# Other positions for every step of the second stage of a two-stage transformer kernel, and 57 unread products in place of 78

### What is the reference?

```python
x = layernorm(x + gated_attention(x))          # stage 1
x = layernorm(x + ffn(x))                      # stage 2, of which:
#   h = rmsnorm(x, g1); q = h @ Wq; c = h @ Wdkv; k = c @ Wuk; v = c @ Wuv      (16 heads of 8)
#   a = softmax(causal(q @ k.T / sqrt(8))); x = x + (a @ v) @ Wo
#   t = rmsnorm(x, g2); logits = t @ gate_w; the two best of 8 experts, softmax over them
#   x = x + sum over experts e of combine[:, e] * (silu(t @ w1[e]) @ w2[e])     (128 -> 256 -> 128)
```

### What does the change do?

Only the tables change. Their effect on the program is in the order of steps on each engine and in the number of unread products; every other instruction is the same and there are as many of them. The file is one line shorter, so a line number of the changed kernel is one less than that of the same line before.

```diff
 NORMAL = {
-    "apply": 0, "deviations": 1.389, "variances": 1.949, "first root": 1.875, "offset": 3.03, "normalize": 3.201,
+    "apply": 0.006, "deviations": 0.338, "variances": 1.143, "first root": 1.766, "offset": 2.868,
+    "normalize": 3.809,
 }
...
 NORMAL_FROM = {
-    2: 2.1, 3: 11.147, 4: 23.015, 5: 51.986, 6: 57.92, 7: 95.104,
+    2: 2.748, 3: 11.969, 4: 22.954, 5: 51.019, 6: 57.813, 7: 92.278,
 }
...
 UNREAD_AT = [
-    -41.492, -38.321, -41.017, -33.363, -37.953, -34.766, -30.553, -28.318, -31.393, -29.084, -25.063, -21.858,
...
+    -33.991, -32.16, -28.904, -19.356, -7.869, -7.51, 0.169, 3.334, 0.778, 0.967, 1.503, 8.507, 15.245, 16.842,
...
```

More of the change, by code:

```diff
@@ L662 @@
 SELECT_AT = [
-    0.977, 5.007, 5.125, 5.47,
+    1.98, 4.906, 5.247, 5.621,
 ]
 VALUE_AT = [
-    4.002, 6.374, 7.5, 7.5,
+    3.633, 6.368, 7.21, 7.5,
 ]
 OF_GROUP = {
-    "shift": -4.217, "values": -9.721,
+    "shift": -4.206, "values": -8.94,
 }
 TURNED = {
-    "keys": -10.146, "queries": -13.164,
+    "keys": -9.987, "queries": -11.855,
 }
-TURN_PITCH = 2.52
+TURN_PITCH = 2.707
 OF_BATCH = {
[L682 to L688, removed]
+    ("next", 0): -37.083, ("nextT", 0): -30.746, ("raw", 0): -29.843, ("raw", 1): -29.646, ("raw", 2): -27.291,
+    ("store", 0): -25.063, ("stack", 0): -21.697, ("turn", 0): 8.238, ("turn", 1): 14.32, ("turn", 2): 23.497,
+    ("turn", 3): 26.693, ("attnT", 0): 29.735, ("project", 0): 30.414, ("statistics", 0): 30.971,
+    ("moments", 0): 31.338, ("root", 0): 31.533, ("scale", 0): 34.249, ("residuals", 0): 36.009,
+    ("tokensT", 0): 35.244, ("split", 0): 35.848, ("logits", 0): 36.707, ("rank", 0): 36.557,
+    ("compare", 0): 36.913, ("combine", 0): 40.32, ("norm", 0): 65.35, ("norm root", 0): 65.371,
+    ("result", 0): 67.549,
@@ L689 @@
 }
 OF_FIRST = {
-    ("qkv", 0): -29.891, ("parts", 0): -29.403, ("qkv", 1): -29.83, ("parts", 1): -29.069, ("qkv", 2): -27.331,
-    ("parts", 2): -26.974, ("qkv", 3): -26.689, ("parts", 3): -26.837,
+    ("qkv", 0): -30.169, ("parts", 0): -29.094, ("qkv", 1): -30.087, ("parts", 1): -27.625, ("qkv", 2): -27.803,
+    ("parts", 2): -27.458, ("qkv", 3): -26.372, ("parts", 3): -25.766,
 }
 OF_SECOND = {
-    ("next", 0): -29.18, ("nextT", 0): -23.318, ("raw", 0): -21.083, ("raw", 1): -20.032, ("raw", 2): -18.047,
@@ L700 @@
-    ("store", 0): -19.95, ("stack", 0): -16.709,
+    ("next", 0): -30.218, ("nextT", 0): -23.94, ("raw", 0): -21.191, ("raw", 1): -19.238, ("raw", 2): -18.432,
+    ("store", 0): -19.758, ("stack", 0): -17.091,
 }
 OF_LAST = {
-    ("turn", 0): 9.042, ("turn", 1): 14.383, ("turn", 2): 20.702, ("turn", 3): 28.26, ("attnT", 0): 29.887,
-    ("project", 0): 31.51, ("statistics", 0): 31.685, ("moments", 0): 31.855, ("root", 0): 31.991,
-    ("scale", 0): 33.417, ("residuals", 0): 31.772, ("tokensT", 0): 35.336, ("split", 0): 36.802,
@@ L708 @@
-    ("logits", 0): 37.423, ("rank", 0): 35.981, ("compare", 0): 36.715, ("combine", 0): 42.144,
-    ("norm", 0): 65.253, ("norm root", 0): 67.114, ("result", 0): 68.243,
+    ("turn", 0): 10.821, ("turn", 1): 17.154, ("turn", 2): 21.015, ("turn", 3): 28.513, ("attnT", 0): 29.326,
+    ("project", 0): 30.513, ("statistics", 0): 32.251, ("moments", 0): 30.364, ("root", 0): 32.532,
+    ("scale", 0): 34.31, ("residuals", 0): 30.741, ("tokensT", 0): 34.497, ("split", 0): 36.325,
+    ("logits", 0): 37.26, ("rank", 0): 36.738, ("compare", 0): 37.68, ("combine", 0): 42.469,
@@ L727 @@
 }
 OTHER_HALF = {
[L731 to L735, removed]
+    ("half parts", 0): -40.794, ("half parts", 1): -39.97, ("half parts", 2): -9.955, ("half parts", 3): -5.597,
@@ L736 @@
+    ("half parts", 4): -5.202, ("half parts", 5): -0.694, ("half scores", 0): 6.765, ("half scores", 1): 6.972,
+    ("half exponentials", 0): 8.856, ("half sums", 0): 9.148, ("half weights", 0): 9.401,
+    ("half turned", 0): 11.034, ("half turned", 1): 16.617, ("half outputs", 0): 17.956,
+    ("half outputs", 1): 19.634, ("half delta", 0): 20.321,
 }
 UNREAD_AT = [
[6 rows of a table removed]
-]
-OFFSET_EARLY = -8.226
-ROWS_FROM = -10.717
-ROWS_PITCH = 1.164
[5 rows of a table added]
+]
+OFFSET_EARLY = -6.602
+ROWS_FROM = -3.474
+ROWS_PITCH = 0.935
```

34 lines of the change are left out of this document (17 added, 17 removed), and 9 rows, old and new, of the table UNREAD_AT.

### What did one profiled run look like?

One profiled execution on the slowest core, in us unless ns is written; L12 is line 12 of the kernel. 1 busy time (PEld: TensorE's weight loads), 2 busy tenths in 40 slices (PEclk: granted clock), 3 DMA queues, 4 the chain that ended last, 5 costly groups with the idle time before them and its releaser, 6 DMA issues.

```text
span 648.0 us, 13739 instructions
## 1 busy us (share of the span) xinstructions
PE 609.5 (94%) x4724; PEld 395.5 (61%) x4745; DVE 481.5 (74%) x1797; ACT 406.1 (63%) x690; POOL 316.1 (49%) x382
## 2 busy tenths in 40 slices
PE   6999989899889999999999999999999999999896
PEld 3586644345446666566666566766666666666785
DVE  2657778857878887987898689878987888753455
ACT  2564546445646666676776576776766677776463
POOL 8030333311342555646654555566555555566763
PEclk8999979659979998999999799999999999999999
DMA  8701005102310240033103400340034000000000
GB/s 306 228 2 35 1 3 166 33 3 98 77 26 1 100 100 3 2 116 82 21 2 115 92 10 3 115 100 3 2 116 101 3 18 3 3 3 16 2 17 17
DMA packets 25271, 34.69 MB, mean 54 GB/s; under 512 B 7849, under 2 KB 14450, under 8 KB 24946
## 3 DMA queue, kind: packets, MB, share of 16 engines
q1 hardware_dynamic: 24450, 33.80, 18.3%
q10 hardware_dynamic: 752, 0.01, 0.1%
HBM read 20.17 MB, written 13.11 MB: 51 GB/s over the span
## 4 chain that ended last, share of the span: by engine, by line
PE 47%; DVE 6%; POOL 2%; ACT 2%; issue 1%; POOLq 0%; DVEq 0%; ACTq 0%
PE turn L1198 13%; PE turn L1190 10%; PE psV L1254 8%; PE psW L1242 6%; PE psS L1224 4%; DVE psS L1476 2%; PE turn L1160 1%; PE turn L1140 1%; DVE late L1541 1%; ACT prob L1383 1%; PE turn L1182 1%; PE turn L1171 1%; POOL late L1050 1%; POOL late L1052 1%; PE turn L1177 1%
## 5 line engine op out<-in xcount | busy, mean ns | idle before, releaser
L1476 DVE CUSTOM_DVE_ANT_0 psS<-psS,maskb 128x128 f32<-128x128 f32 (+1 forms) x498 | 232.0, 518 | 58.5 <-PE psS L1224 56.2
L1383 ACT ACTIVATE prob<-psW 128x1024 f32<-128x1024 f32 (+1 forms) x192 | 182.8, 952 | 79.1 <-PE psW L1242 78.3
L1037 POOL TENSOR_SCALAR_AFFINE_SELECT prob<-prob 128x512 f32<-128x512 f32 x128 | 80.3, 638 | 211.6 <-ACT prob L1383 201.4
L1198 PE MATMUL turn<-wexp,late 128*128 128x128 f32 x1016 | 128.9, 280 | 0.8 <-DVE late L1541 0.4
L1198 PEld LDWEIGHTS turn<-wexp,late 128*128 128x128 f32 x1016 | 119.3, 192 | 9.8 <-issue 5.7
L1224 PE MATMUL psS<-kT,qT 24*128 24x256 f32 (+1 forms) x498 | 112.6, 419 | 7.3 <-DVE top L1476 6.3
L1541 DVE SCALAR_TENSOR_TENSOR late<-late,turn 128x512 f32<-128x512 f32 x128 | 86.0, 684 | 42.3 <-ACT late L1340 42.0
L1242 PE MATMUL psW<-qT,kT 26*128 26x256 f32 (+2 forms) x512 | 95.4, 409 | 8.4 <-ACT prob L1383 6.8
L1340 ACT ACTIVATE late<-turn 128x512 f32<-128x512 f32 x128 | 76.6, 599 | 37.8 <-PE turn L1190 31.0
L1254 PE MATMUL psV<-prob,va 128*32 128x512 f32 (+3 forms) x1024 | 93.8, 463 | 1.0 <-DVE late L1449 0.8
L1242 PEld LDWEIGHTS psW<-qT,kT 26*128 26x128 f32 x512 | 44.8, 189 | 74.2 <-issue 43.6
(11 more groups left out here) (283 smaller groups left out, 772.2 us busy)
## 6 DMA issues: line engine op xcount, KB each, us to landing
kT<-stackk SPq DMA_DIRECT2D x28, 192.0 KB
qT<-stackq SPq DMA_DIRECT2D x28, 192.0 KB
qT<-shiftT SPq DMA_DIRECT2D x256, 2.0 KB
stackk<-ks SPq DMA_DIRECT2D x7, 512.0 KB, 3.2
stackq<-qs SPq DMA_DIRECT2D x7, 512.0 KB, 4.2
prob<-in_xT SPq DMA_DIRECT2D x4, 512.0 KB, 6.7
X<-in_x SPq DMA_DIRECT2D x1, 2048.0 KB, 16.7
out<-late SPq DMA_DIRECT2D x8, 256.0 KB, 2.4
```

Of the source, the lines that this page charges most:

```text
L1037: pool.affine_select(out=blk, in_=blk, compare_op=ALU.is_ge, fill=0.0, base=0, pattern=[[0, 4], [1, P]], channel_multiplier=-1).then_inc(s ...
L1198: last = mm(into[:, D * c:D * c + D], hid[:, n % 2, k, P * c:P * c + P], wexp2[:, n, k, :], start=(k == 0), stop=(k == 1))
L1383: A(into, src, ACT.Exp).then_inc(s["exp_ready"], 1)
L1476: last = V.tensor_tensor_reduce(at, at, maskb[:, T - P * (c + 1):T], 1.0, BIG, ALU.add, ALU.max, top[:, u % 2, c, 2 * p + j:2 * p + j + 1])
```

### How long did it take before?

| what | value |
|---|---|
| median of 3 runs | 646.39 us (645.78 to 647.63) |
| the profiled execution | 649.76 us |
| its span, first to last instruction | 648.0 us |
| mean granted TensorE clock in it | 0.951 of 2.4 GHz |
| TensorE busy | 609.5 us, 94% |
| VectorE busy | 481.5 us, 74% |
| ScalarE busy | 406.1 us, 63% |
| GpSimd busy | 316.1 us, 49% |

### What was expected?

TensorE, busy 94% of the span, was taken as the bound. Gains of 4.7 + 2.7 - 0.5 + 1.2 + 2.0 = 10.1 us, subtracted from the median of 646.39, gave 636.3 us, range 629.5 to 645.

### What happened to the run time?

Run time went down by 3.1%.

| | before | changed |
|---|---|---|
| first comparison | 646.09 us (644.45 to 647.63, 4 runs) | 626.25 us (623.01 to 629.65, 4 runs) |
| changed kernel run again, 6 runs | 645.92 us (17 runs) | 629.83 us (628.65 to 633.26) |

The ratios are 0.9694 [0.9634, 0.9754] and 0.9743 [0.9706, 0.9781]; the brackets are 95% intervals, and they overlap. The experiments ran in three groups on three chips (e1 to e4, e5 to e8, e9 to e12; e8 is the changed kernel run again), each beside the kernel before, whose median was 645.72, 645.92 and 645.89 us. That is close enough to compare medians across the groups. Sizes are taken against e8: 16.1 us gained, where 10.1 were forecast. Executions over 1.5% above the fastest of their kernel (3 of the 12 of e1, and 2 of the 12 of e3, its profiled one among them) are left out of the medians.

A forecast was written before the change was run, and what follows sets the result against it.

The forecast's parts named there:

- 21 products fewer: Unread products, 19 of them ahead of the first hidden unit: dropping them wins 2.0 us, as most stand where TensorE waits.
- Batch 2: Weights (2,8) to (2,10): earlier variances and offset end ScalarE's idle time at normalize of batch 5, winning 2.7 us.
- my chain: Batch 2: GpSimd's late root of batch 5 delays VectorE's offset, then ScalarE's normalize and oT, for which TensorE's turn waits.
- Batch 4: Weights (4,2) to (4,4): spreading VectorE's deviations and variances behind different maxima wins 4.7 us, lower bound 1.35.
- New crowding: VectorE behind maximum (2,20): 1.4 us more work there loses 0.5 us, bounds 0 and 1.4 plus a clock fall (3.0).
- The sign of being wrong that was named: Near weight (2,10): new waits of TensorE for a maximum would show the forecast wrong.
- Tail: Last batch: split (7,0) ahead of the logits' vector rows removes TensorE's 1.25 us wait, winning 1.2 us.
- Edits costed at nothing: Add 5 later on GpSimd, weight and score pairs, DMA order: no cost, as GpSimd has 25 us idle per batch.
- Rival 3: Attention-only part, 60 to 192 us: fewer products let the clock fall, 3.0 us per 6.8 at half clock, slower; chance 0.12.

The follow-up runs named there:

- e1: The kernel before, its order kept, with the changed kernel's 57 unread products: 646.72 us, ratio 0.9989.
- e4: The changed kernel without any unread product in the second stage: 629.51 us, ratio 0.9753.
- e5: The kernel before without any unread product in the second stage: 645.51 us, ratio 0.9979.
- e8: The changed kernel run again, nothing altered, beside the kernel before: 629.83 us, ratio 0.9743.
- e9: The changed kernel with hidden (7,3) and hidden (7,6) of the last expert back at their places of before: 630.44 us, ratio 0.9764.
- e12: The list of the kernel before up to weight (1,0), then the changed kernel's order: 632.93 us, ratio 0.9807.
- e3: The kernel before with the new positions of normal work (apply to normalize) for all batches: 643.07 us, ratio 0.9943.
- e6: The changed kernel's steps and products up to weight (2,0), then the order of before: 640.99 us, ratio 0.9893.
- e2: The changed kernel with the 78 unread products of before at their old positions: 636.26 us, ratio 0.9847.
- e7: The steps and products of before up to weight (2,0), then the changed kernel's order: 634.49 us, ratio 0.9829.
- e11: The kernel before with only ScalarE's normalize (5) moved later, behind batch 2's heads and the exponential of weight (2,8): 646.8 us, ratio 1.0024.
- e10: The kernel before with the new positions of normal work (apply to normalize) for batches 5 to 7 only: 639.69 us, ratio 0.9917.

### Why was the prediction too small?

The direction and the places named were right; the size was not. The forecast of 636.3 us was 6.5 to 10 us too high: 626.25 lies below the lower end of its range, 629.5, and 629.83 just above it. Two terms of the sum failed, the one for the front above all, and batch 2.

- *21 products fewer, 2.0.* **The step that failed most.** The front was given this one term: its products were priced, and its new order was put at nothing, because I looked for stalls batch by batch and took the front only for its clock. The runs show in its place a gain of the new front of 4.9 us (e6) that neither of its two changes gives to the kernel before by itself: the new 57 in the old order gain nothing (e1), and the new order with the old 78 loses 6.4 us against the changed kernel (e2) and is no faster than e7 with the old front. Without any products the whole new order wins 16.0 us (e5 to e4). With it go 4 to 5 us less of waits for exponentials and maxima; whether these are the cause stays open, since e4 has as many waits as the kernel before without its loss, and e2 has few of them without the gain.
- *Batch 2, forecast 2.7, bounds 0 and 3.65.* **The second step that failed**, in size. (2,8) to (2,10) lost 4.8 us, over the upper bound; batch 2 lost 4.5 and 5.5 us in the two executions. I left in the sum the apply (1.15) and 1 us for a normalize that still delays an exponential. The stretch ended at 4.53, 0.6 above the same stretch of batch 5 in the new list (3.94), and normalize was over before it began. The mechanism was half of it, as e11 shows: ScalarE's queue is worth 0.7 us in the stretch and nothing in the whole, and the wait on VectorE for the same root stayed. That wait of 0.55 us is in the earlier trace rows, but my chain left it out.
- *Batch 4, forecast 4.7.* Right: 9.00 to 4.30 us, at full clock, and e10 ties it to the positions of normal work. The size was low by 0.9 to 1.2 (batch 4 lost 5.6 in e10, 5.9 in the changed kernel), since I stopped counting at weight (4,4), 364.5 us, and the half clock lasted to 366.4; e10 gets 0.85 back there. The Trainium skill, "TensorE: Matmul & The Clock Gate", Terms (half of the time at half rate is lost), gave 5.1 for the same place and came nearer, as it counts all 6.8 us.
- *New crowding, −0.5, bounds 0 and 1.4 plus a fall.* Within its bounds and too small. Behind weight (2,10) the excess over batch 5 grew by 1.5 us, some 0.8 of it unread products, and by 0.9 more in the first execution, where the clock fell at 236.9. The waits of 0.61 and 0.20 us at 248 us are four weights later, behind logits, offset and rank; the whole stretch there is nearer to batch 5 than before (0.5 over it, 1.4 before). The sign of being wrong that was named, new waits for a maximum near (2,10), came, with a price of some 0.7 us.
- *Tail, 1.2.* The number is near by luck. From weight (7,0) to the end 112.8 us became 111.9 in both executions: 0.9. The wait of 1.25 us at hidden (7,0) went, but waits for gates behind it grew from 0.54 to 1.73, and the stretch from hidden (7,0) to the end from 33.3 to 34.6. So "nothing else can take this up" failed. The 0.9 lie ahead of hidden (7,0), where 2.2 were won and 1.25 is the named wait; what the rest is stays open.
- *Edits costed at nothing.* Right for add 5: the period went down by 0.3 us, not up, and TensorE waits for no add.
- *Rival 3, slower by the clock.* Its sign came: the half clock between 90 and 192 us is 37.1 us before, 37.7 and 50.8 in the changed kernel. The loss didn't, since the front's other gains were larger. Its price of 3.0 for 6.8 us at half clock, taken from the row at 360 us, is 0.44 us for each us; executions of one list have 0.25 to 0.32 in the front. What the rival left out is the other side: each product that lifts the clock takes TensorE's own time, and e5, with 34 us more of half clock than before, takes the same time without them. The Trainium skill's rule on the same page (What's actually happening) that activity releases the clock agrees with these traces; the slower kernel that one would derive from it alone isn't what was measured.

The sum with measured terms: batch 4 5.9, batch 2 5.5, batches 3 and 5 together 0.8, batch 7 0.9, batch 6 −0.2, front 4.9: 17.8, against 16.1 measured by medians; the profiled execution of before was 3.4 us above its median, and may have carried more of a stall than the timed runs do on average. The terms from batch 2 on are 12.9 of these, where e7's medians have 11.4.

### What carries over to other kernels?

Where one late result (here GpSimd's root) holds up two queues, moving one of the two consumers wins next to nothing, so follow each queue that waits for it before costing the move. In a stage where TensorE isn't the bound, sum its waits by releaser over the whole stage: waits of at most 1.1 us make 8 us here, with no single stall to be seen. The sum says where to look and not what will be won. Busy-work that lifts the clock has to be timed against none at all, and again when the order around it has changed. A stall that is gone from one stretch is to be looked for in the next.

### What did the runs show of the hardware?

- Stage 1 is the same code in every kernel here and took 56.8 to 60.4 us in the profiled executions, and the stretch from weight (0,0) to (1,0) of one program took 64.9 and 69.3 us. Batches 4 to 6 of the changed kernel repeat to 0.1 us. A change in the front of this kernel can't be sized from one trace of each.
- Half clock costs less than half of its time where TensorE also waits: 13.6 us more of it in the front went with 4.4 us more time, in two executions of the changed kernel. e4 has 17 us more of it than the changed kernel run again and takes the same time, but without 57 products.
- The single fall in batch 6 came in e7 and e12, with an old front and the new rest, at 506.6 and 507.6 us, and in none of the four other traces with the same list of steps there (changed, again, e4, e9). Windows of e7, in the fall and ahead of it:

```profile
506.60:510.00 3.40, 3.40 (x21) 3.17 (x20) 1.52 (x5) 1.88 (x5) 1.33 (x3) 0.50 0.01 1
503.20:506.60 3.40, 2.71 (x27) 1.35 (x24) 3.40 (x10) 1.79 (x3) 3.32 (x4) 1.00 0.00 0
```

  TensorE was busy 2.71 of 3.40 us ahead of it. The changed kernel run again has the same wait of 0.46 us for an exponential there as e7, without a fall. Why it falls in only two of the six stays open.
- VectorE's offset, 128x4 elements, took 0.15 us at 125.9, 0.53 at 224.5 and 1.03 at 245.6 in one execution of the changed kernel. What differs is GpSimd. Over all traces the offset took 0.12 to 0.17 us where GpSimd wasn't in an instruction, and up to 1.25 where it was, and then it ended 0.01 to 0.08 us after GpSimd's instruction did. Here GpSimd's product of an add runs to 246.59 and the offset to 246.61:

```profile
245.54 1.05 POOL L1049 TENSOR_TENSOR late<-late,comb 128x512 f32<-128x512 f32 x1
245.58 1.03 DVE L1439 SCALAR_TENSOR_TENSOR off<-mv,rs 128x4 f32<-128x4 f32 x1
```

  The 0.98 us of the offset that the prediction counted in batch 4's crowd (at 357.99) is of this kind: an add of GpSimd ran to 358.95, and the offset ended at 358.97.
